# Attention sums on ScalarE, an expert list by one-hot matmuls, two GNN layers in one block, a feature-major feed-forward

### Which function is being tuned?

```python
x = x + gat(layernorm(x), W, a, src, dst)
x = x + experts(layernorm(x), w_gate, b_gate, W1, b1, W2, b2)
x = x + sage(layernorm(x), src, dst, W_self0, W_neigh0, b0, W_self1, W_neigh1, b1)
x = x + quantised_ffn(layernorm(x), w_gate, w_up, w_down)

def gat(x):                                  # 1024 -> 1024
    h = x @ W
    e = exp(-leaky_relu((h @ a_l)[src] + (h @ a_r)[dst]))
    return elu(segment_sum(e * h[dst], src) / (segment_sum(e, src) + EPS))

def experts(x):                              # 8 experts, 1024 -> 512 -> 1024, one for each node
    probs = softmax(x @ w_gate + b_gate)
    y = relu(x @ W1[e] + b1[e]) @ W2[e] + b2[e]     # e = argmax(probs)
    return y * max(probs)

def sage(h):                                 # two layers, relu after the first
    mean = segment_sum(h[src], dst) / max(degree, 1)
    return h @ W_self + mean @ W_neigh + b

def quantised_ffn(x):                        # 1024 -> 384 -> 1024
    x = act_qdq(x)                           # 16 bits, one scale from the largest value of the whole tensor
    up, gate = act_qdq(x @ qdq(w_up).T), act_qdq(x @ qdq(w_gate).T)
    gate = act_qdq(gate * fixed_qdq_u16(sigmoid(gate)))
    return act_qdq(gate * up) @ qdq(w_down).T    # weights: 4 bits, blocks of 32
```

### What does the change do?

Attention: the sums of both sides move from one VectorE operation to ten ScalarE operations, ELU's negative part too, and the splitting of the hidden features is spread over three steps. Experts: slot list by ten fp16 matmuls of one-hot tables straight into SBUF in place of scatter and read-back through DRAM; the biases are loaded onto all 128 partitions by GpSimd's queue and added by VectorE in place of being added by matmuls with one row; the first weights are asked for at once, and the first GNN weight is loaded and split here. GNN: both layers stand in one straight-line block, with a ring of three accumulators, the next weight put into `w` piece by piece as the last tile releases it, and the feed-forward weights quantised and turned beside the third stage. Feed-forward: gate and up are made with features on partitions and 417 nodes as columns, all gate parts ahead of all up parts, quantising runs over three feature tiles, and no turning is needed before the last product. The diff is cut to its core.

```diff
@@ attention_phase
-                dve.wait_ge(s_left, t + 1)
-                left = ps_left[:].unsqueeze(1).broadcast_to([P, T, P])
-                right = g.sides[:, :, 1:2].broadcast_to([P, T, P])
-                link = chain(dve, s_sums, t, 2, 2)
...
+            def leak(t, p, m):
+                dve.wait_ge(s_sums, t + 2)
+                dve.scalar_tensor_tensor(leaky[:, p], sums[:], NEG_SLOPE, sums[:], ALU.mult, ALU.max).then_inc(s_leaky, 1)
...
-                dve.tensor_scalar(below[:], ps_h[:, p, :], inv[:, p:p + 1], 0.0, ALU.mult, ALU.min).then_inc(s_below, 1)
...
+            pipeline(dve, T, [(diagonal, 0), (invert, 4), (low, 2), (finish, 4), (pad, 2), (leak, 1), (h_lows_first, 1), (h_lows_rest, 2), (route, 5)])
...
-                act.wait_ge(s_below, t + 1)
+                act.wait_ge(s_inv, 3 * t + 6)
+                act.wait_ge(s_x1, 2 * t + 1)
+                act.activation(below[:], ps_h[:, p, :], ACT.Relu, scale=neg_inv[:, p:p + 1]).then_inc(s_elu_parts, 1)
                 act.activation(above[:], ps_h[:, p, :], ACT.Relu, scale=inv[:, p:p + 1]).then_inc(s_elu_parts, 1)
-                act.activation(below[:], below[:], ACT.Exp).then_inc(s_elu_parts, 1)
+                wait_apart(act, g.always, s_elu_parts, 3 * t + 1)
+                act.activation(below[:], below[:], ACT.Exp, scale=-1.0).then_inc(s_elu_parts, 1)
+            def add_sides(t, p, m):
+                act.wait_ge(s_left, t + 1)
+                act.wait_ge(s_leaky, t + 1)
+                for j in range(T):
+                    ins = act.activation(sums[:, j, :], ps_left[:], ACT.Identity, bias=g.sides[:, j, 1:2])
+                ins.then_inc(s_sums, 1)
...
+            pipeline(act, T, [(elu_parts, 4), (high, 2), (h_highs_rest, 2), (add_sides, 1), (h_highs_first, 1), (root, 4), (exponent, 1), (h_highs_some, 1),
+                              (exps_of, 5), (take_turned, 4)])
...
@@ expert_phase
+            sp.dma_start(w1_t[:, 0], w1[0].rearrange("(k p) m -> p k m", p=P)).then_inc(s_w1[0], 16)
...
+            def fetch(t, p, m):
                 pool.wait_ge(s_turn, t + 1)
                 pool.tensor_copy(token_col[:, p:p + 1], tokens[:, ds(t, 1)]).then_inc(s_token_col, 1)
                 wait_apart(pool, g.always, s_token_col, t + 1)
                 pool.indirect_dma_start(rows[:, p, :], None, g.normed_dram, bass.IndirectOffsetOnAxis(token_col[:, p:p + 1], 0)).then_inc(s_rows[p], 16)
...
+            def load_b1(t, p, m):
+                expert = expert_of(t)
+                wait_apart(pool, g.always, s_biased, t + 1)
+                pool.dma_start(b1_t[:, p, :], b1[ds(expert, 1), :].broadcast_to([P, M])).then_inc(s_b1[p], 16)
...
+            link(dve.tensor_scalar(low_i[:], g.slot[:], P - 1, None, ALU.bitwise_and))
+            link(dve.tensor_scalar(high_i[:], g.slot[:], 7, None, ALU.arith_shift_right))
+            link(dve.tensor_tensor(at_tile[:], g.col_id[:, 0:S].unsqueeze(1).broadcast_to([P, T, S]), high_i[:].unsqueeze(2).broadcast_to([P, T, S]), ALU.is_equal))
...
+            dve.wait_ge(s_listed, 1)
+            dve.tensor_copy(tokens[:], ps_hidden[:, 0:S]).then_inc(s_tokens, 1)
...
+            def add_b1(t, p, m):
+                wait_apart(dve, g.always, s_hidden, t + 3)
+                wait_apart(dve, g.always, s_b1[p], 16 * m + 16)
+                dve.tensor_tensor(hidden[:, p, :], ps_hidden[:], b1_t[:, p, :], ALU.add).then_inc(s_biased, 1)
...
-                dve.tensor_copy(y[:, p, :], ps_y[:, p, :]).then_inc(s_y_taken, 1)
...
+                dve.wait_ge(s_b2[p], m * 16 + 16)
+                dve.tensor_tensor(y[:, p, :], ps_y[:, p, :], b2_t[:, p, :], ALU.add).then_inc(s_y_taken, 1)
...
+            def take_hidden_t(t, p, m):
+                act.wait_ge(s_hidden_t, t + 1)
+                act.activation(hidden_t[:].rearrange("p k c -> p (k c)"), ps_hidden_t[:], ACT.Relu).then_inc(s_hidden_taken, 1)
...
+            pe.wait_ge(s_slot, 15)
+            for t in range(T):
+                last = pe.matmul(ps_hidden[:, 0:S], at_row[:, t, :], at_tile[:, t, :], start=t == 0, stop=t == T - 1)
+            last.then_inc(s_listed, 1)
...
-                pe.wait_ge(s_relu, t + 1)
-                pe.wait_ge(s_b1, t + 2)
-                for side in (0, 1):
-                    pe.matmul(ps_hidden[:], g.ones_r[0:1, :], b1_t[0:1, p, side, :], start=(side == 0), stop=False)
+                pe.wait_ge(s_biased, t + 2)
                 for k in range(K):
-                    last = pe.matmul(ps_hidden[:], rows_t[:, p, k, :], w[:, 0, k, :], start=False, stop=(k == K - 1))
...
@@ sage_phase
+            def quantise(i):
+                dve.wait_ge(s_rows[i % 2], rows_loaded(i))
...
+            def w_highs(m, first, end):
+                for k in range(first, end):
+                    act.wait_ge(s_w_in[k % 3], 16 * w_loads(m, k))
+                    w_done(act, m - 1, k)
+                    act.activation(w[:, 0, k, :], w_raw[m][k % 3], ACT.Copy).then_inc(s_w_high, 1)
...
+            def turn_w(i):
+                pe.wait_ge(s_quant, 7 * i + 7)
+                turn(2 * T + i, rows[i % 2])
...
+            for s in range(T + 1):
+                if s < T:
+                    turn_feat(s)
+                if s:
+                    multiply(0, s - 1, s - 1, q_near(0, s - 1))
+            for t in range(T):
+                add_up(0, t)
+                if t:
+                    turn_out(t - 1)
+                multiply(1, T + t, t, q_own(0, t))
+            for t in range(T):
+                multiply(2, 2 * T + t, t, q_near(1, t))
+                if t == 0:
+                    turn_out(T - 1)
+                else:
+                    turn_w(t - 1)
+            for t in range(T):
+                add_up(1, t)
+                multiply(3, 3 * T + t, t, q_own(1, t))
...
@@ feed_forward_phase
+            def gated(i):
+                dve.wait_ge(s_sig, i + 1)
+                link = chain(dve, s_gated, i, 3)
+                link(dve.tensor_scalar(sig[:, i % 2, :], sig[:, i % 2, :], S_MAX / 65536.0, ROUND / 65536.0, ALU.min, ALU.add))
+                link(dve.scalar_tensor_tensor(gate[:, i, :], sig[:, i % 2, :], ROUND / 65536.0, gate[:, i, :], ALU.subtract, ALU.mult))
...
+            def together(i):
+                link = chain(dve, s_o, i, 3)
+                link(dve.tensor_scalar(up[:, i, :], up[:, i, :], factor[:, 3:4], ROUND, ALU.mult, ALU.add))
+                link(dve.scalar_tensor_tensor(gate[:, i, :], up[:, i, :], ROUND, gate[:, i, :], ALU.subtract, ALU.mult))
...
+            def product(u, first, end):
...
+                for n in range(first, end):
+                    k, (l, r) = n // 3, TERMS[n % 3]
+                    ins = pe.matmul(ps_ring[:, u % 4, 0:b - a], w_gu[:, side * KI + i, r, k, :], q_t[:, l, k, a:b], start=n == 0, stop=n == STEPS - 1)
...
+            for t, half in turns[:2 * ahead]:
+                turn(t, half)
+            turns = turns[2 * ahead:]
+            for u in range(SIDE):
+                for q in range(4):
+                    if turns and not (u == 0 and q == 0):
+                        turn(*turns.pop(0))
+                    product(u, STEPS * q // 4, STEPS * (q + 1) // 4)
+            for u in range(SIDE, 2 * SIDE):
+                for q in range(4):
+                    if u == SIDE and q == 2:
+                        level_up(1)
+                    if u == SIDE and q == 3:
+                        level_down(1)
+                    if u == SIDE + 6 and q == 0:
+                        level_up(2)
+                    if u == SIDE + 6 and q == 1:
+                        level_down(2)
+                    product(u, STEPS * q // 4, STEPS * (q + 1) // 4)
+            for n in (3, 4):
+                level_up(n)
+                level_down(n)
...
@@ build
-            w = sb("w_sage", [P, 2, K, D], F32R, late)
...
             nodes = sb("neighbours", [P, T, 2, D], F32R, late)
-            for n in (0, 1):
-                neighbour_phase(nc, g, n, ins[f"L1_gnn_W_neigh{n}"], w, nodes, ffn_sources)
-                aggregate_phase(nc, g, n, ins[f"L1_gnn_W_self{n}"], ins[f"L1_gnn_b{n}"], w, nodes)
+            sage_phase(nc, g, [ins[f"L1_gnn_W_{side}{n}"] for n in (0, 1) for side in ("neigh", "self")], [ins[f"L1_gnn_b{n}"] for n in (0, 1)],
+                       ffn_sources, w, nodes)
...
```

More of the change, by code:

```diff
@@ L100, in step @@
                 stage(t, t % 2, t // 2)
-    if pairs is None and first >= end:
+    if unrolled or pairs is None and first >= end:
         for s in range(count + deepest):
@@ new lines, in sage_phase @@
+        ps_acc = ps("ps_acc", [P, 3, D])
+        w_scale, w_inv = g.before[:, 0:D // W_BLOCK], g.before[:, D // W_BLOCK:2 * D // W_BLOCK]
+        y = [pair[:, p, :].bitcast(F32) for p in (0, 1)]
+        x2 = [four[:, p, :] for p in (0, 1)]
+        normed = [four[:, 2 + p, :] for p in (0, 1)]
+        work, relued = four[:, 0, :], four[:, 1, :]
+        bias_rows = [four[:, 2, :], pair[:, 0, :].bitcast(F32)]
+        out_t = pair
```

(182 more changed lines are left out.)

1467 lines of the change are left out of this document (759 added, 708 removed).

### Where does the old version spend its time?

How to read it: one execution, slowest core, us unless ns; L and a number is a source line. 1 busy time by engine, 2 the same in 40 slices (tenths; PEclk the granted TensorE clock), 3 DMA queues, 4 the chain that set the end, 5 groups by cost and what they waited for, 6 DMA issues and landing times. The chain is left out here.

```text
span 1757.9 us, 18199 instructions
## 1 busy us (share of the span) xinstructions
PE 1391.7 (79%) x6208; PEld 1072.4 (61%) x6209; DVE 836.9 (48%) x1259; ACT 363.8 (21%) x464; POOL 68.2 (4%) x75
## 2 busy tenths in 40 slices
PE   1999539889605999947997999959949999579528
PEld 1777427777502444425885888847838888469517
DVE  6999156777420212125533222134645444355575
ACT  5222253334301111103113111120021000112100
POOL 0000002111021000000100000000000000000000
PEclk9999869989756999977998999979979999789759
DMA  4100732332256355546626434345445333510002
GB/s 167 36 26 15 225 128 74 134 101 73 81 90 210 144 203 203 216 191 239 232 115 224 126 125 128 108 191 188 159 175 187 137 129 119 206 45 0 0 0 117
DMA packets 83434, 231.39 MB, mean 132 GB/s; under 512 B 8724, under 2 KB 35622, under 8 KB 76085
## 3 DMA queue, kind: packets, MB, share of 16 engines
q1 hardware_dynamic: 77253, 210.37, 34.1%
q0 software_dynamic: 3488, 11.54, 2.0%
q10 hardware_dynamic: 2640, 8.80, 1.2%
HBM read 155.30 MB, written 75.39 MB: 131 GB/s over the span
## 5 line engine op out<-in xcount | busy, mean ns | idle before, releaser
L166 PE MATMUL neighbour_ps_out<-w_sage,neighbour_feat_t 128*128 128x512 f32 x960 | 227.3, 398 | 18.4 <-DVE w_sage L149 15.9
L166 PE MATMUL aggregate_ps_own<-w_sage,aggregate_feat_t 128*128 128x512 f32 x960 | 221.7, 390 | 0.0
L166 PEld LDWEIGHTS neighbour_ps_out<-w_sage,neighbour_feat_t 128*128 128x128 f32 x960 | 183.9, 193 | 58.2 <-issue 15.9
L1648 PE MATMUL aggregate_ps_sum<-neighbours,aggregate_counts 128*128 128x512 f32 x800 | 189.1, 396 | 36.3 <-DVE aggregate_counts_rest L1591 36.3
L166 PEld LDWEIGHTS aggregate_ps_own<-w_sage,aggregate_feat_t 128*128 128x128 f32 x960 | 179.5, 188 | 36.8
L1648 PEld LDWEIGHTS aggregate_ps_sum<-neighbours,aggregate_counts 128*128 128x128 f32 x800 | 153.1, 192 | 69.4 <-DVE aggregate_counts_rest L1591 37.1
L166 PE MATMUL attend_ps_h<-hidden_split,attend_weights 128*128 128x512 f32 x600 | 152.5, 416 | 6.3 <-DVE attend_weights L742 6.3
L166 PEld LDWEIGHTS attend_ps_h<-hidden_split,attend_weights 128*128 128x128 f32 x600 | 119.6, 201 | 35.4 <-DVE attend_weights L742 6.5
L592 PE MATMUL hidden_ps_h<-w_gnn,hidden_normed_t 128*128 128x512 f32 x480 | 138.0, 418 | 0.0
L1603 DVE TENSOR_TENSOR aggregate_work<-aggregate_work,aggregate_ps_own 128x1024 f32<-128x1024 f32 x20 | 24.4, 1222 | 150.8 <-PE aggregate_ps_own L166 150.8
L592 PEld LDWEIGHTS hidden_ps_h<-w_gnn,hidden_normed_t 128*128 128x128 f32 x480 | 85.1, 193 | 13.3
(11 more groups left out here) (282 smaller groups left out, 1675.0 us busy)
## 6 DMA issues: line engine op xcount, KB each, us to landing
expert_w_t<-in_L_ffn_W SPq DMA_DIRECT2D x16, 2048.0 KB, 9.5
aggregate_feat_t<-nodes_t_dram SPq DMA_DIRECT2D x20, 1024.0 KB, 6.4
aggregate_counts_raw<-turned_dram SPq DMA_DIRECT2D x20, 640.0 KB, 4.0
nodes_t_dram<-neighbour_feat_t SPq DMA_DIRECT2D x10, 1024.0 KB
nodes_t_dram<-aggregate_out_t SPq DMA_DIRECT2D x10, 1024.0 KB, 8.3
neighbour_feat_t<-nodes_t_dram SPq DMA_DIRECT2D x10, 1024.0 KB, 4.8
aggregate_work<-in_L_gnn_W_self SPq DMA_DIRECT2D x16, 512.0 KB, 4.5
turned_dram<-graph_counts SPq DMA_DIRECT2D x10, 640.0 KB, 7.4
```

The source lines that it names most:

```text
L166: last = pe.matmul(out[:, a:b], left(l, k), right(r, k)[:, a:b], start=start and n == 0, stop=stop and n == 2)
L1648: last_mm = pe.matmul(ps_sum[:, a:a + HALF], left[:, j, :], nodes[:, j, r, a:a + HALF], start=start, stop=stop)
```

### What were the times without the change?

| | before |
|---|---|
| median of three runs | 1760.05 us |
| profiled execution, its own time | 1759.89 us |
| its span | 1757.9 us |
| PE busy | 1391.7 us (79%) |
| PE weight loads busy | 1072.4 us (61%) |
| DVE (VectorE) busy | 836.9 us (48%) |
| ACT (ScalarE) busy | 363.8 us (21%) |
| POOL (GpSimd) busy | 68.2 us (4%) |
| mean granted TensorE clock | 0.895 of full |
| DMA | 231.39 MB, mean 132 GB/s |

### What happened to the run time?

The edit saved 10.6% of the run time.

| | before | after |
|---|---|---|
| median time | 1758.37 us (four runs) | 1572.55 us (four runs, 1569.43 to 1573.70) |
| ratio to before | | 0.894 (95% interval 0.8922 to 0.8959) |
| span of the profiled execution | 1757.9 us | 1570.5 us |
| PE busy | 1391.7 us | 1349.9 us |
| PE not busy (span less busy) | 366.2 us | 220.6 us |

The account below looks back on a forecast made before the run. TensorE was taken to bound the kernel, its idle time at phase borders and a little of its work being what could be won. The terms summed to minus 197 us, or 1563; 1565 us was put, range 1520 to 1625.

Parts of the forecast that it names:

- Expert list: Token list ahead of the first rows: one-hot matmuls leave about 20 us of the 56.7 us pause, minus 37 us.
- Bias matmuls: Expert stage: matmuls adding biases go; 20 of their 26.7 us counted, given 194 GB/s already drawn and 9.4 MB of loads.
- Attention: Attention stage: 36.4 us wait for VectorE's sums; ScalarE has room for them, two thirds taken, minus 24 us.
- GNN layers: GNN borders: one block with weights replaced early takes back about 55 us of waits at sums, normalised tiles and weight splits.
- at equal cost: Weight turns move from the last stage into the GNN block, claimed to cost the same there; no separate size given.
- Feed-forward: Last stage, 258 to about 197 us: weight turns leave, gate's quantising hides behind up, no hidden tile turned; minus 61 us.
- The way in which the kernel might have become slower: Expert stage stays at 194 GB/s, 340 instead of 270 us; GNN borders stall some 25 us each; near 1770 us; slower 0.03.

### Why was the prediction right in the total, and where its steps missed?

The forecast was 1565 us with a range from 1520 to 1625 us, and 1572.55 us was measured. **The main cause is the one it named: TensorE's idle time between and inside the stages went, 145.6 of the 187.4 us of the span (366.2 us not busy before, 220.6 us after).** By the stages, 44.5 us of it went in the GNN layers and 40.6 us in the feed-forward, where what comes next is now asked for or computed while TensorE still multiplies. Another 43.6 us went ahead of the experts' first rows, where matmuls make the token list in place of a way through DRAM; attention gave 17.5 us and the hidden features 8.8 us, and the expert tiles stood 9.4 us longer. Three runs that took one thing back show the largest parts. With the GNN stages' first loads held back until the stage ahead was done, all else as changed, the kernel took 1619.52 us, 47.0 us more. With up's products held back until the gate had been quantised it took 1599.87 us, 27.3 us more. With the token list through DRAM again it took 1587.61 us, 15.1 us more. Of the 41.8 us by which TensorE's busy time fell, 26.7 us are the bias matmuls that are gone. Point by point:

- **Expert list, forecast -37 us: right, but not all of it stays.** The stretch from the first expert matmul to the first rows fell from 57.9 to 18.4 us. With the list scattered to DRAM and read back, all else as changed, the stretch was 45.0 us, so matmuls in place of DRAM are worth 26.6 us. The other 13 us, by the timelines, came 5.3 us ahead of the first scatter, where VectorE's chain is shorter, 3.5 us on the way through DRAM and 4.0 us between the list and the rows. The whole kernel lost only 15.1 us with the list through DRAM, since its expert tiles ran 10.6 us faster. In the changed kernel the first tiles start into 4 MB of weights for the first expert and 4 MB for the next GNN stage, and ScalarE stood 15.8 us for a piece of the GNN weight with the first tile's hidden features waiting behind it, and TensorE 7.8 us for these. With that piece behind the features the kernel took 1564.39 us, 8.2 us less. The Trainium skill, "TensorE: Matmul & The Clock Gate", section "Architectural detail: the array is 16× 32×32, not 1× 128×128", says that ScalarE's queue is strictly first in, first out; the trace agrees, with those 15.8 us.
- **Bias matmuls, forecast -20 of 26.7 us: right in size (the tiles took 21.9 us less), wrong in the reason for the missing part.** TensorE was busy for 31.4 us less in the tiles, but stood 9.4 us more. The doubt was that the 9.4 MB of broadcast biases would meet a DMA stream that already ran at 194 GB/s. The stream rose to 279 GB/s in the mean, with many slices of 400 to 421 GB/s in the first tiles, so 194 GB/s was no bound; and of TensorE's waits only one of 2.4 us ended with the load of an expert's weight, and none with that of a bias. What held the gain down was the queue on ScalarE named above: with the piece of the GNN weight behind the features the tiles took another 7.2 us less. The biases alone were not put back. The Trainium skill, "DMA: Bandwidth & Descriptors", section "Bandwidth", has 425 GB/s for a load of 16 MB on one core; the slices of up to 421 GB/s agree.
- **Attention, forecast -24 us: right in size (-22.5 us), wrong in part in the reason.** The step was that VectorE's sums cause the 36.4 us of waiting and that ScalarE can take them. Of these, 20.1 us were one wait at the stage's start, in which VectorE split the hidden features for 14.2 us ahead of the sums. There the move did not help: with the sums alone put back on VectorE the first product came 5.7 us sooner than in the changed kernel. From there on the tiles took 12.6 us more with the sums on VectorE, so there ScalarE could take them with a gain. Net the stage took only 7.0 us more. In VectorE's finish of the tiles a pause for ScalarE's exponential fell from 21.7 us in all to 6.4 us. Which of the remaining edits brings the other 15 us was not run apart.
- **GNN layers, forecast -55 us: too much by 17 us.** The waits that the forecast meant to take back fell by 56.0 us: at the first sums from 36.3 to 2.3 us, at the first normalised tiles from 28.0 to 18.6 us, and at the split of the weights from 15.9 to 3.3 us. The step that failed is the entry for the feed-forward's weight turns, "at equal cost". The cost was about equal: in the feed-forward they had been 12.6 us of busy time and 10.0 us of waits. Here the 72 turning matmuls add 9.6 us of busy time (33.8 us in 232 matmuls, against 13.2 and 11.0 us in 160 before) and 13.5 us in which TensorE waits for VectorE's split of the turned blocks, 23 us. But their removal was entered as a gain in the feed-forward, and their arrival here was put at nothing. Small gains elsewhere in the block make up the difference to 17 us.
- **Feed-forward, forecast -61 us: 55.2 us came.** The gap between the last gate and up product and the first last-layer product fell from 59.3 to 19.8 us. Of these 39.5 us the overlap of the gate's chain with up is worth 27.3 us, by the run that held up's products back. The start fell from 38.5 to 21.3 us, since the weights come turned; products themselves took as long as before (92.2 and 93.8 us, then 50.1 and 49.9 us).
- **The hidden features, not in the forecast: -10.2 us.** Ten stores of counts, 6.5 MB in all, had been queued ahead of the stores that free the two blocks into which ScalarE puts the flips, and TensorE stood 16.9 us. Alternating the stores ended it; with the old order put back the kernel took 1581.48 us, 8.9 us more. The forecast put this edit, three lines of the diff, at nothing. That it makes up for more than half of the GNN step's 17 us is luck, and so is a part of the total's nearness.

The way in which the kernel might have become slower did not come about: neither did the expert stage stay at 194 GB/s, nor did changing the weight in place stall the borders (3.3 us in all).

### What carries over to other kernels?

Price a border by what the next stage asks for first and by when it can be asked for: loads held back to the border cost 47.0 us here, and the ring of accumulators and the weight changed in place then closed nothing by themselves (55.8 us of waits at the borders, 54.7 us before the change). When work moves to another stage, enter it twice, as a gain where it leaves and as a cost where it arrives, with the waits of the engine that feeds it. In an in-order queue, a step that waits for a distant load belongs behind the step that the critical engine needs next; look for it wherever a new early load is put beside a short path, and look at the order of plain stores too, since they free buffers.

### What was not expected of the hardware?

- DMA ran at 0.76 of its engines' time and 279 GB/s over 206 us of expert tiles, with bias broadcasts, gathers, weight loads and stores together, and TensorE was busy for 187.4 us of them.
- A wait of TensorE's list can be put down to an instruction that is not its cost: with attention's sums put back from ScalarE on VectorE the wait named after them went from 18.3 to 15.8 us, while the stage became 7.0 us longer.
